# A VectorE unit in chunk 1, and accumulators transposed before they are summed, in a cross-attention loop

## What was changed

`E_UNITS` goes from 15 to 16: VectorE and GpSimd make a unit in chunk 1 too, and ScalarE's ACTIVATE of that block is 1024 wide. The two accumulators are each transposed from their bank to SBUF in chunk 0; the nine columns in use of each 32 are summed, and the reciprocal taken, behind the unit of chunk 1; the product stands behind the unit of chunk 2, the last transpose behind that of chunk 3. `power` is split into `factors` and `power`, in the same order.

```diff
--- before.py
+++ after.py
@@ -78,7 +78,7 @@
 EW = 512
 EH = EW // 2
 E_BLOCK = BPC - 2
-E_UNITS = NC - 2
+E_UNITS = NC - 1
 EXP2_OFF = 2
 EXP2_LEAD = 0x3a8bec00 - EXP2_OFF * 2 ** 23
 EXP2 = [9.525652885437012, 28.199888229370117, 45.54460906982422, 132.23011779785156]
@@ -300,7 +300,7 @@
 
         def e_count(ph, c):
 
-            return ph * E_UNITS + max(c - 1, 0) + 1
+            return ph * E_UNITS + c + 1
 
         def e_low(ap):
 
@@ -669,7 +669,7 @@
                 for c in range(NC):
                     m = ph * NC + c
                     stage(m % 2, m, c * CT, ph % NG * G)
-                    if c != 1 and c < NC - 1:
+                    if c < NC - 1:
                         powers(ph, c)
 
 
@@ -824,8 +824,8 @@
                 for s in range(BPC):
                     exponentials(f + s, f + (s + 1 + AHEAD), shared(s))
                 for s in range(BPC, 2 * BPC):
-                    exponentials(f + s, f + (s + 1 + AHEAD))
-                with act.Fori(0, E_UNITS // 2) as r:
+                    exponentials(f + s, f + (s + 1 + AHEAD), shared(s - BPC))
+                with act.Fori(0, (NC - 3) // 2) as r:
                     for s in range(2 * BPC, 4 * BPC):
                         exponentials(f + s, r * (2 * BPC) + (f + s + 1 + AHEAD), shared(s % BPC))
                 for s in range((NC - 1) * BPC, BPP):
@@ -1128,11 +1128,11 @@
             with dve.If(dve.value_load(flag[0:1, 0:1]) > 0):
                 general_shift_dve(dve)
 
-            def add_acc(ph):
+            def turn_acc(ph):
 
                 dve.wait_ge(values_done, V_AHEAD + VPC * NC * (ph + 1))
-                acc_chain.step(dve.tensor_copy(acc_sb[:], ps[:, ACC[0], :]))
-                acc_chain.step(dve.tensor_tensor(acc_sb[:], acc_sb[:], ps[:, ACC[1], :], ALU.add))
+                acc_chain.step(dve.transpose(acc_t[:].rearrange("p n d -> p (n d)"), ps[:, ACC[0], :]))
+                acc_chain.step(dve.transpose(acc_sb[:], ps[:, ACC[1], :]))
 
             acc_chain = Chain(dve, acc_step)
             halves = (slice(0, EH), slice(EH, EW))
@@ -1155,11 +1155,10 @@
                                              in1=e_low(e_t[:, cols]), op0=ALU.max, op1=ALU.subtract
                                              ).then_inc(e_step, 1)
 
-            def power(ph, c):
-
-                block = ph * BPP + c * BPC + E_BLOCK
+            def factors(ph, c):
+
                 done = E_STEPS * (e_count(ph, c) - 1)
-                a, b, d, e = EXP2
+                a, d = EXP2[0], EXP2[2]
                 for n, cols in enumerate(halves):
                     dve.wait_ge(e_step, done + 2 + n + 1)
                     dve.scalar_tensor_tensor(out=e_u[:, cols], in0=e_f[:, cols], scalar=a,
@@ -1170,6 +1169,12 @@
                     dve.scalar_tensor_tensor(out=e_f[:, cols], in0=e_u[:, cols], scalar=d,
                                              in1=e_f[:, cols], op0=ALU.add, op1=ALU.mult
                                              ).then_inc(e_step, 1)
+
+            def power(ph, c):
+
+                block = ph * BPP + c * BPC + E_BLOCK
+                done = E_STEPS * (e_count(ph, c) - 1)
+                b, e = EXP2[1], EXP2[3]
                 for n, cols in enumerate(halves):
                     dve.wait_ge(e_step, done + 6 + n + 1)
                     dve.wait_ge(e_pow_ready, e_count(ph, c))
@@ -1183,28 +1188,36 @@
                         in0=e_u[:, cols], scalar=b, in1=e_f[:, cols], op0=ALU.add, op1=ALU.mult
                         ).then_inc(e_probs, 1)
 
-            def turn_acc():
-                acc_chain.step(dve.transpose(acc_t[:].rearrange("p n d -> p (n d)"), acc_sb[:]))
+            def divide_acc():
+                both = [acc_t[:, :, 0:DH + 1], acc_sb[:].rearrange("p (n d) -> p n d", d=R)[:, :, 0:DH + 1]]
+                acc_chain.step(dve.tensor_tensor(both[0], both[0], both[1], ALU.add))
                 acc_chain.step(dve.reciprocal(att_rden[:], acc_t[:, :, DH]))
+
+            def normalise_acc():
                 acc_chain.step(dve.tensor_tensor(
                     acc_t[:, :, 0:DH], acc_t[:, :, 0:DH],
                     bass.AP(att_rden[:].tensor, att_rden[:].offset,
                             [list(att_rden[:].ap[0]), [1, HQ // R], [0, DH]]), ALU.mult))
 
+            def turn_rows(ph):
+                if ph > 1:
+
+                    dve.wait_ge(o_written, 16 * G * (ph - 1))
+                dve.transpose(att_rows[:], acc_t[:].rearrange("p n d -> p (n d)")).then_inc(att_ready, 1)
+
             for ph in range(PHASES):
-                take(ph, 0)
-                if ph:
-                    add_acc(ph - 1)
-                power(ph, 0)
-                if ph:
-                    turn_acc()
-                    if ph > 1:
-
-                        dve.wait_ge(o_written, 16 * G * (ph - 1))
-                    dve.transpose(att_rows[:], acc_t[:].rearrange("p n d -> p (n d)")).then_inc(att_ready, 1)
-                for c in range(2, NC - 1):
+                for c in range(NC - 1):
                     take(ph, c)
+                    if ph and c == 0:
+                        turn_acc(ph - 1)
+                    factors(ph, c)
                     power(ph, c)
+                    if ph and c == 1:
+                        divide_acc()
+                    if ph and c == 2:
+                        normalise_acc()
+                    if ph and c == 3:
+                        turn_rows(ph)
 
 
             dve.wait_ge(x1_bo_ready, 1)
```

## The program it belongs to

```python
logits = jnp.einsum('bhsd,bhtd->bhst', qh, kh) / jnp.sqrt(jnp.asarray(DEPTH, qh.dtype))
attn = jax.nn.softmax(logits, axis=-1)
out = jnp.einsum('bhst,bhtd->bhsd', attn, vh)
```

## The kernel as it stood

| what | value |
|---|---|
| time, median of 3 runs | 789.95 us (789.76 to 790.29) |
| profiled execution | 791.05 us, span 789.3 us |
| ACT, PE busy | 730.0 us (92%), 705.8 us (89%) |
| DVE, POOL busy | 603.9 us (77%), 187.1 us (24%) |
| chain that ended last | ACT 57%, of it line 815 56%; issue 26%; PE 10%; DVE 3% |
| mean granted TensorE clock | 0.989 |
| DVE L1134, copy of an accumulator, 128x512 | 0.68 us |
| DVE L1135, sum of the accumulators, 128x512 | 0.69 us |
| DVE L1204, the turned rows, first and last start | 167.0 and 668.7 us, 7 times |

### Profiler output for the unedited kernel

The page is one execution under the profiler, slowest core; times in us unless marked ns, Lnnn a source line. Parts: engine busy times, 40 slices in busy tenths (PEclk is TensorE's granted clock), DMA queues, the critical chain, the costliest instruction groups (busy, mean ns, idle before and its releaser), DMA issues.

```text
span 789.3 us, 36672 instructions
## 1 busy us (share of the span) xinstructions
PE 705.8 (89%) x15149; PEld 317.0 (40%) x15149; DVE 603.9 (77%) x1714; ACT 730.0 (92%) x650; POOL 187.1 (24%) x329
## 2 busy tenths in 40 slices
PE   8998999989999999989989999999999999899874
PEld 4464344334443444344433443344434433444342
DVE  4668688768886888678867887788868886888784
ACT  4477999999999999999999999999999999999853
POOL 4437122212221222122211221122212221222113
PEclk9999999999999999999999999999999999999987
DMA  5454111111111111111111111111111111111000
GB/s 139 120 177 158 40 47 36 37 43 44 36 37 43 48 36 36 41 44 41 35 41 45 42 35 42 45 43 35 37 44 46 36 37 41 39 35 36 3 1 27
DMA packets 37044, 38.37 MB, mean 49 GB/s; under 512 B 8968, under 2 KB 35402, under 8 KB 36948
## 3 DMA queue, kind: packets, MB, share of 16 engines
q1 hardware_dynamic: 35840, 36.52, 15.7%
q10 hardware_dynamic: 1108, 0.53, 0.2%
HBM read 30.14 MB, written 6.42 MB: 46 GB/s over the span
## 4 chain that ended last, share of the span: by engine, by line
ACT 57%; issue 26%; PE 10%; DVE 3%; ACTq 1%; POOL 1%; DMA 1%; POOLq 0%; DVEq 0%
ACT probs L815 56%; PE ps L1439 2%; PE ps L1392 1%; PE ps L1400 1%; PE ps L1430 1%; PE ps L1575 1%; PE ps L1383 1%; DMA wq_sb<-in_L_xattn_Wq_dram 1%; ACTq L828 1%; PE ps L1671 1%; PE ps L1545 1%; DVE probs L1235 0%; PE ps L1365 0%; ACTq L813 0%; PE ps L1746 0%
## 5 line engine op out<-in xcount | busy, mean ns | idle before, releaser
L815 ACT ACTIVATE probs<-ps 128x1536 f32<-128x1536 f32 (+1 forms) x536 | 669.4, 1392 | 2.1 <-PE ps L1545 1.9
L1575 PE MATMUL ps<-probs,v_op 64*9 64x512 f32 (+1 forms) x8256 | 523.0, 496 | 0.0
L1545 PE MATMUL ps<-q_op,k_op 59*32 59x512 bf16 x6432 | 332.9, 379 | 62.1 <-ACT probs L815 59.7
L1545 PEld LDWEIGHTS ps<-q_op,k_op 59*32 59x32 bf16 x6432 | 102.0, 89 | 347.1 <-issue 257.0
L1148 DVE TENSOR_SCALAR e_t<-ps 128x256 f32<-128x256 f32 x240 | 90.7, 420 | 140.7 <-PE ps L1545 140.7
L1575 PEld LDWEIGHTS ps<-probs,v_op 64*9 64x9 f32 x8256 | 171.7, 86 | 61.5 <-issue 4.4
L665 POOL TENSOR_SCALAR e_pow<-e_t 128x512 int32<-128x512 int16 x120 | 74.6, 622 | 356.3 <-DVE e_t L1148 356.3
L658 POOL COPY v_op<-v_all 128x108 f32<-128x108 f32 x136 | 64.8, 477 | 167.4 <-PE ps L1575 166.9
L1176 DVE SCALAR_TENSOR_TENSOR e_f<-e_f,e_pow 128x256 f32<-128x256 f32 x240 | 98.6, 450 | 0.0
L1170 DVE SCALAR_TENSOR_TENSOR e_f<-e_u,e_f 128x256 f32<-128x256 f32 x240 | 90.4, 418 | 0.0
L1165 DVE SCALAR_TENSOR_TENSOR e_u<-e_f 128x256 f32<-128x256 f32 x240 | 90.2, 417 | 0.2
(11 more groups left out here) (202 smaller groups left out, 277.4 us busy)
## 6 DMA issues: line engine op xcount, KB each, us to landing
k_op<-k_parts_dram SPq DMA_DIRECT2D x544, 36.0 KB
k_parts_dram<-k_parts SPq DMA_DIRECT2D x17, 288.0 KB, 2.9
k_op<-k_parts_dram SPq DMA_DIRECT2D x272, 12.0 KB
ctx_nat<-in_ctx_dram SPq DMA_DIRECT2D x16, 192.0 KB, 3.0
q_op<-q_parts_dram SPq DMA_DIRECT2D x32, 48.0 KB
q_parts_dram<-q_parts SPq DMA_DIRECT2D x2, 384.0 KB, 3.5
x_nat<-in_x_dram SPq DMA_DIRECT2D x1, 512.0 KB, 3.8
o_t<-att_rows SPq DMA_DIRECT2D x28, 16.0 KB
```

The source lines that it names most:

```text
L815: act.activation(probs[:, b % NP].rearrange("p u t -> p (u t)")[:, 0:columns], ps[:, bank:bank + BU, :].rearrange("p u t -> p (u t)")[:, 0 ...
L1545: return pe.matmul(ps[a:a + P // G, bank, :], k_op[W2 * r:W2 * r + KR, kslot, i, P * j + a:P * j + a + P // G], q_op[W2 * r:W2 * r + KR, q ...
L1575: last = pe.matmul(ps[32 * k:32 * k + DH + 1, ACC[h], a:b], v_op[W2 * h:W2 * h + W2, slot, j, (DH + 1) * k:(DH + 1) * (k + 1)], probs[W2 * ...
```

## A guess before measuring

ScalarE's exponentials were taken to bound the eight phases. One narrow exponential per phase saves 0.37 us, 3.0 us in all, off 789.95 us, with VectorE's lag costing nothing: 787.1 us, range 786.3 to 789.0.

## Measured

New time over old: 0.9972, so close to no change.

| | before | changed |
|---|---|---|
| median of 11 runs each | 789.95 us | 787.73 us |
| ratio of the two | | 0.9972 (0.9963 to 0.9981) |
| profiled execution, its span | 791.05, 789.3 us | 787.33, 785.6 us |
| ScalarE's first to last exponential of the eight phases, by starts | 668.2 us | 666.2 us |

The change saves 2.2 us. Most of it lies inside the eight phases (2.0 us in the pair of traces). The two profiled spans differ by 3.7 us; the 1.7 us beyond that lie outside the phases, where the change touches nothing.

What follows compares the result with a forecast made beforehand.

Steps and rivals of the forecast that it cites:

- A narrow exponential saves 0.37 us in each of eight phases: ScalarE, one exponential per phase: narrow takes 0.93 or 0.96 us against 1.34 or 1.33 wide, 3.0 us saved in all.
- The transposes from the banks cost about what the copy and the sum did, 0.7 us each, and the sum over nine columns 0.3: VectorE's accumulator work stays near its old length: two transposes about 0.70 us each, nine-column sum and product about 0.3 each.
- The case feared: VectorE's transposes from a bank take 1.4 us each, chunk 1 lags 2.05 us, 794 us; slower by over 0.2% given 0.08.
- VectorE is 0.65 us late at chunk 1, then 0.5, then not at all: VectorE ends unit 0 at 5.6 us against a period of 4.95: lag 0.65 us, then about 0.5, 0 and 0.
- 1.0 us of lateness is free: 0.4 at the bank and 0.6 of lead of TensorE on ScalarE: At chunk 1: 0.4 us before TensorE needs the bank, 0.6 before ScalarE's next exponential; the 0.65 us lag fits.
- The sum: Whole kernel: 0.37 us saved in each of eight phases, 3.0 us, with nothing lost to VectorE's lag; 787.1 us.

## Review

### Why the prediction was right in direction and range, and where it missed

The main cause of the measured gain: ScalarE bounds the phases, and the change makes one of its exponentials in each phase 1024 wide instead of 1536. In phase 0 that gave 0.41 us, all that was expected (0.37). In phases 1 to 7 VectorE began the take of chunk 1 (the four steps in which it reads its bank of scores) 0.62 us after the scores were done, and ScalarE stalled for 0.30 us; each of these phases gained 0.22 us. 0.41 + 7 x 0.22 = 2.0 us of the 2.2 measured (789.95 to 787.73 us, ratio 0.9972, 0.9963 to 0.9981). Lateness below is the start of a take less the end of its scores.

- *A narrow exponential saves 0.37 us in each of eight phases.* Right in size: without a late take chunk 1 of phases 1 to 7 went from 5.32 to 4.95 us. The section "What ACT_TABLE_LOAD costs" of the page "ScalarE: Activation LUTs" in the Trainium skill puts an ACTIVATE at 0.833 ns per element, by which 512 elements fewer would save an estimated 0.43 us. Chunk 1 of phase 0 agrees, 5.34 to 4.91 us; in the later phases the saving was 0.06 us smaller.
- *The transposes from the banks cost about what the copy and the sum did, 0.7 us each, and the sum over nine columns 0.3.* Right: 704, 716 and 296 ns. With the new handling of the accumulators alone, and no unit in chunk 1, the kernel took 789.56 us, no change. The case feared, a transpose from a bank at twice the length (1.4 us), did not come.
- *VectorE is 0.65 us late at chunk 1, then 0.5, then not at all.* Right in chunk 1: 0.62 us. In chunk 2 it was 0.12 us and not 0.5, no more than with the same accumulator steps and no unit in chunk 1. The unit and the sum took 4.74 us there (415.72 to 420.46), and the stall had stretched chunk 1 to 5.24 us, so VectorE caught up.
- *1.0 us of lateness is free: 0.4 at the bank and 0.6 of lead of TensorE on ScalarE.* This step failed. The prediction took the 0.4 us between the end of the take and TensorE's next scores for slack. In the kernel before that end is 427.80 and the scores start at 428.18:

```profile
427.05 0.75 DVE L1154 SCALAR_TENSOR_TENSOR e_f<-ps,e_t 128x256 f32<-128x256 f32 x2
```

In the kernel after the same distance is 0.35 us with TensorE waiting, and it is 0.35 in the three other kernels with a late take too. So nearly all of the 0.38 us is the time from VectorE's last step to TensorE's first matmul, and about 0.03 was free. The prediction took ScalarE's next start for 429.4 us; the trace has it at 429.06. The kernel with one accumulator left out, whose take is on time, shows the slack at the very place: the take ends at 416.05, the scores run from 416.42 to 417.02, and the exponential starts at 417.33, 0.31 us later, where it starts 0.05 us after its scores when it waits for them. Free were thus 0.02 + 0.26 us on top of the 0.05 by which a punctual take follows its scores, together 0.33 us of lateness, and not 1.0. A lateness of 0.62 us stalls ScalarE by 0.30, seven times: 2.1 us of the 3.0 that were expected.
- *The sum.* 3.0 forecast, 2.2 measured, and not 3.0 - 2.1 = 0.9: the kernel before lost 0.13 us in chunk 2 of each of phases 1 to 7 (5.08 against 4.95 us), which the kernel after does not, and that gives 0.9 us back. The prediction had no such term, so it was partly luck that the time fell into its range: a gain of 0.9 us alone would have meant 789.05 us, just outside it. Most of those 0.9 us belong to the stall itself: with a transpose less, so no late take, chunk 2 loses 0.09 again, and in all four kernels that stall in chunk 1 it lasts 4.94 to 4.95 us. The late take thus cost 0.30 - 0.09 = 0.21 us per phase, 1.4 us in all, which is what the kernel gained without it (787.73 to 786.32 us). Why chunk 2 loses time was not tried. In the kernel before TensorE's scores follow ScalarE's starts there by 0.40 us instead of 0.27, behind four blocks full of values; that fits with TensorE having fallen behind in chunk 1, but is only read from a trace and not shown.

That the late take is the cause, and neither TensorE's own work in chunk 1 nor the later handing over of accumulators or exponentials, was shown by shifting the take. With one transpose of 0.7 us less in chunk 0 (one accumulator left out of the sum) the kernel took 786.32 us and chunk 1 4.95 us. With a spare one more behind chunk 0's unit it took 791.76 us and chunk 1 5.84. With one taken from inside chunk 0's unit and a spare one put behind it, so that only the take was late (0.50 us), chunk 1 lasted 5.09 us and not 4.95. With the unit in chunk 1 but the accumulators handled all in chunk 0 as before, the take was 2.56 us late and the kernel took 801.68 us, 1.4% slower than the original. Spreading the steps over chunks 1 to 3, which by itself moves nothing, is thus what turns 11.6 us of loss into 2.2 us of gain.

### What to carry to other kernels

When an engine with idle time on average takes over work, ask how late it may come at each handing over, and not how much idle time it has: here VectorE idled 0.77 us per chunk and could be only 0.33 us late. The distance between one engine's last step and the next engine's first is not slack until a place is found where it is shorter; look for it in a stretch where that wait does end last. Read the next start of the bounding engine from its own row, and spread side work so that no single handing over carries more than its slack.

### What the runs showed of the hardware

- A stall of ScalarE is under-reported by its idle time. Back-to-back exponentials of 1.46 us start 1.33 to 1.34 us apart, so their rows overlap, by 0.12 us and more (rows of up to 1.60 us, by 0.27). A stall first eats that overlap: 0.30 us of it show as 0.10 us of idle, 0.15 as none, 2.21 as 2.03. The interval between starts tells it, the idle column doesn't. The section "What ACT_TABLE_LOAD costs" of the page "ScalarE: Activation LUTs" in the Trainium skill states an overlap of about 93 ns; here it is 0.12 to 0.27 us, and the measured figure counts.
- From the end of VectorE's step to the start of the TensorE matmul that waits for it, 0.35 us pass (417.12 to 417.47), the same in four kernels.
- A VectorE transpose of 128x512 fp32 takes 0.70 to 0.72 us from PSUM and 0.70 to 0.71 from SBUF. It holds the engine for 0.74 to 0.75 us when the engine waits for its end before the next step, for 0.63 when it does not.
- A clearing of a 128x512 tile (0.48 us) on VectorE right ahead of the very first take made that take 0.7 us later and phase 0's first chunk 0.70 us longer (5.65 to 6.35): no slack was left there.
